# Block-diagonal autocorrelation attention with a quantised feed-forward: weighted products added to key products on VectorE for the second heads, ninth weight unit rounded behind them

## The edit

For the second heads VectorE adds `S1[1]` into `KS[1]`, 128 x 1024 float32 twice, and TensorE takes the sum alone through the four tables. For the first heads nothing changes in tile 0. In tile 1 the product with `S1` comes first in the sum rather than last. The ninth unit (number 8) is rounded by GpSimd behind the second heads' key and held products, and TensorE transposes it behind their aggregates; VectorE takes unit 11 behind `largest_token(0)` and not ahead of the second residual. Unit 14 lands in room 6, unit 15 in room 7 and unit 16 in room 0, where before they were rooms 0, 6 and 7.

```diff
@@ -44,7 +44,7 @@
 
 
 
-GU_ROOMS = [0, 1, 2, 3, 0, 1, 2, 3, 0, 1, 4, 5, 2, 3, 0, 6, 7, 1, 4, 5, 2, 3]
+GU_ROOMS = [0, 1, 2, 3, 0, 1, 2, 3, 0, 1, 4, 5, 2, 3, 6, 7, 0, 1, 4, 5, 2, 3]
 WD_ROOMS = ["U", 0, "q2", 1, 2, "U", 0, 1]
 FIRST_EXTRA, THIRD_EXTRA = GU_ROOMS.index(GU_SLOTS), GU_ROOMS.index(GU_SLOTS + 2)
 WT_SLOTS = 12
@@ -345,6 +345,7 @@
         weights_done = sem("weights_done")
         key_prod_done = sem("key_prod_done")
         weighted_done = sem("weighted_done")
+        joined_done = sem("joined_done")
         held_prod_done = sem("held_prod_done")
         x1_done = sem("x1_done")
         stats2_done = sem("stats2_done")
@@ -642,7 +643,7 @@
             pool.wait_ge(u_swapped[1], 64)
             for words in floors(region[:, EXTRA_AT:EXTRA_AT + 2 * GU_ROOM]):
                 pool.memset(words, FLOOR).then_inc(floors_set, 1)
-            weights(9)
+            weights(8)
             key_products(1)
             held_products(1)
             full(pool, "agg", 0, 1)
@@ -1039,8 +1040,12 @@
             residual(0, 0)
             weights(10)
             weighted(1)
+            for k in range(2):
+                dve.wait_ge(weighted_done, 2 + k + 1)
+                dve.wait_ge(key_prod_done, 2 + k + 1)
+                dve.tensor_tensor(KS[1][:, k], KS[1][:, k], S1[1][:, k], ALU.add).then_inc(joined_done, 1)
             residual(0, 1)
-            weights(READY)
+            weights(READY - 1)
 
 
             def normalised(t):
@@ -1060,6 +1065,7 @@
             residual(1, 0)
             normalised(0)
             largest_token(0)
+            weights(READY)
             residual(1, 1)
             normalised(1)
             dve.wait_ge(rstd2_done, 1)
@@ -1305,17 +1311,22 @@
 
                 bank = use("agg", h, t)
                 if t == 0:
+                    if h == 0:
+                        for j in range(4):
+                            pe.wait_ge(weighted_done, j // 2 + 1)
+                            pe.matmul(bank, table(C_AGG, j), S1[h][:, j // 2, j % 2, :], start=(j == 0), stop=False)
                     for j in range(4):
-                        pe.wait_ge(weighted_done, 2 * h + j // 2 + 1)
-                        pe.matmul(bank, table(C_AGG, j), S1[h][:, j // 2, j % 2, :], start=(j == 0), stop=False)
-                    for j in range(4):
-                        pe.wait_ge(key_prod_done, 2 * h + j // 2 + 1)
-                        mm = pe.matmul(bank, table(C_AGG, j), KS[h][:, j // 2, j % 2, :], start=False, stop=(j == 3))
+                        if h == 0:
+                            pe.wait_ge(key_prod_done, j // 2 + 1)
+                        else:
+                            pe.wait_ge(joined_done, j // 2 + 1)
+                        mm = pe.matmul(bank, table(C_AGG, j), KS[h][:, j // 2, j % 2, :], start=(h == 1 and j == 0), stop=(j == 3))
                 else:
+                    pe.wait_ge(weighted_done, 2 * h + 2)
+                    pe.matmul(bank, const[:, C_SUM:C_SUM + P], S1[h][:, 1, 0, :], start=True, stop=False)
                     for j in range(4):
                         pe.wait_ge(held_prod_done, 2 * h + j // 2 + 1)
-                        pe.matmul(bank, table(C_AGG, j), US[h][:, j // 2, j % 2, :], start=(j == 0), stop=False)
-                    mm = pe.matmul(bank, const[:, C_SUM:C_SUM + P], S1[h][:, 1, 0, :], start=False, stop=True)
+                        mm = pe.matmul(bank, table(C_AGG, j), US[h][:, j // 2, j % 2, :], start=False, stop=(j == 3))
                 filled(mm, "agg", h, t)
 
             def spread(bank, columns):
```

## What the kernel has to compute

```python
# attention: Q = layernorm(x), K = V = context; per channel, 8 heads of 128 channels, L = 256
corr = ifft(fft(q) * conj(fft(k))).real          # circular correlation over the sequence
w, idx = top_k(corr, 11); w = softmax(w)
out = sum_i w_i * v[min(idx_i + pos, L - 1)]     # gather, clamped at the last position
x = x + tanh(g_xattn) * out
# feed-forward: layernorm, rmsnorm, tokens rounded to 8 bits
q, s = quant_act(rms(layernorm(x)) * w_rms)
Wq, ws = quant_w(W)                              # row maximum, W / scale rounded to -127..127
h = silu(q @ Wgq.T * s * wsg) * (q @ Wuq.T * s * wsu)
out = quant(h) @ Wdq.T * s2 * wsd
x = x + tanh(g_ffn) * out
```

## The kernel as it stood

| what | value |
|---|---|
| time before, median of 3 (lowest to highest) | 186.71 us (184.99 to 188.03) |
| the profiled execution's own time | 186.72 us |
| its span, slowest core (core 4); all cores | 184.2 us; 180.4 to 184.2 us |
| busy: PE, VectorE, ScalarE, GpSimd | 149.7, 152.1, 111.0, 120.2 us |
| chain that ended last, by engine | PE 40%, DVE 33%, DMA 8% |
| chain, line L1310 in the stretch 72.5 to 76.0 us | 3.44 us |
| chain, line L1313 in the stretch 76.0 to 80.1 us | 4.16 us |
| chain, lines L1317 and L1318, 80.1 to 85.4 us | 4.20 and 1.06 us |

### One profiled run, no edit

The page is one execution under the profiler, slowest core; times in us unless marked ns, Lnnn a source line. Parts: engine busy times, 40 slices in busy tenths (PEclk is TensorE's granted clock), DMA queues, the critical chain, the costliest instruction groups (busy, mean ns, idle before and its releaser), DMA issues.

```text
span 184.2 us, 2933 instructions; the slowest of 8 cores (180.4 to 184.2 us)
## 1 busy us (share of the span) xinstructions
PE 149.7 (81%) x1061; PEld 106.5 (58%) x1061; DVE 152.1 (83%) x232; ACT 111.0 (60%) x145; POOL 120.2 (65%) x119
## 2 busy tenths in 40 slices
PE   0374699389797799996069999999999877999993
PEld 0121675147543345442057998999777645789893
DVE  0379989999999985958899779999997899999363
ACT  2054428971429374403189799998579798737560
POOL 1010994649996899990549879999987606068800
PEclk9999789969998789988756999999999999999999
DMA  4999997496954999999976931789998080000131
GB/s 140 262 313 309 341 354 247 123 351 221 297 123 153 333 287 325 308 299 319 327 272 207 301 147 35 277 305 311 304 311 300 10 299 4 0 4 28 32 114 57
DMA packets 8780, 40.28 MB, mean 219 GB/s; under 512 B 1346, under 2 KB 3522, under 8 KB 5056
## 3 DMA queue, kind: packets, MB, share of 16 engines
q1 hardware_dynamic: 8768, 40.11, 67.5%
HBM read 37.49 MB, written 1.05 MB: 209 GB/s over the span
## 4 chain that ended last, share of the span: by engine, by line
PE 40%; DVE 33%; DMA 8%; issue 6%; ACT 5%; POOL 4%; SPq 2%; DVEq 0%; POOLq 0%
DVE am L873 13%; PE work L1418 11%; PE work L1374 7%; DMA raw<-in_wgu 4%; PE work L1317 4%; DMA xl<-in_x 4%; PE work L1281 3%; PE work L1301 3%; PE slots L1232 3%; DVE region L1091 3%; POOL stage L581 2%; PE work L1313 2%; DVE region L1162 2%; PE work L1250 2%; DVE region L1118 2%
## 5 line engine op out<-in xcount | busy, mean ns | idle before, releaser
L684 ACT ACTIVATE wT<-slots 128x2048 bf16<-128x2048 int8 (+1 forms) x22 | 40.0, 1857 | 16.1 <-PE slots L1232 16.1
L873 DVE TENSOR_REDUCE am<-raw 128x2 f32<-128x2050 f32 (+2 forms) x20 | 47.4, 2372 | 1.6 <-DMA raw<-in_wgu 0.8
L581 POOL TENSOR_SCALAR stage<-raw,rw 128x1024 int8<-128x1024 f32 x31 | 34.3, 1120 | 13.9 <-DVE rw L896 13.3
L1374 PE MATMUL work<-region,wT 128*128 128x256 bf16 (+1 forms) x352 | 42.2, 278 | 1.1 <-ACT region L833 1.1
L1374 PEld LDWEIGHTS work<-region,wT 128*128 128x128 bf16 (+1 forms) x352 | 34.9, 100 | 6.7 <-ACT region L833 1.9
L1418 PE MATMUL work<-region 128*128 128x128 bf16 x352 | 24.0, 220 | 1.3 <-ACT region L846 1.3
L1418 PEld LDWEIGHTS work<-region 128*128 128x128 bf16 x352 | 20.6, 98 | 4.7 <-ACT region L846 2.3
L873 DVE TENSOR_REDUCE am<-region 128x2 f32<-128x2050 f32 (+1 forms) x9 | 22.7, 2520 | 0.1
L1250 PE MATMUL work<-region,const 128*128 128x512 f32 x28 | 14.6, 665 | 9.6 <-DMA const<-in_fwd 7.5
L733 ACT ACTIVATE region<-work 128x512 f32<-128x512 f32 x14 | 8.2, 595 | 16.9 <-PE work L1250 12.4
L695 ACT ACTIVATE region<-slots 128x2048 bf16<-128x2048 int8 x8 | 15.0, 1871 | 5.5 <-PE slots L1238 5.5
(11 more groups left out here) (126 smaller groups left out, 252.6 us busy)
## 6 DMA issues: line engine op xcount, KB each, us to landing
raw<-in_wgu SPq DMA_DIRECT2D x15, 1024.0 KB, 9.9
raw<-in_wd SPq DMA_DIRECT2D x5, 1376.0 KB, 7.6
region<-in_wgu SPq DMA_DIRECT2D x6, 1024.0 KB, 12.6
region<-in_wd SPq DMA_DIRECT2D x3, 1376.0 KB, 10.0
region<-in_ctx SPq DMA_DIRECT2D x2, 512.0 KB, 7.4
xl<-in_x SPq DMA_DIRECT2D x2, 512.0 KB, 7.7
region<-region SPq DMA_DIRECT2D x4, 256.0 KB, 3.6
out<-xl SPq DMA_DIRECT2D x7, 128.0 KB, 1.8
```

The lines of the kernel that those rows point to most:

```text
L581: pool.tensor_scalar(to[:, g * D:(g + 1) * D], raw_gu(u)[:, g, :], rw[:, u, g:g + 1], QMAX, ALU.mult, ALU.mult).then_inc(rounded_by_pool, 1)
L684: act.activation(wT[:, u % WT_SLOTS].rearrange("p g (b e) n -> p (g b) e n", e=QUAD)[:, 0:blocks], slot_bytes(at, 0, blocks), ACT.Copy).th ...
L873: dve.tensor_reduce(am[:, u, 0:n], src, AX_X, ALU.max, apply_absolute_value=True).then_inc(row_max_done, 1)
L1374: mm = pe.matmul(bank[0:n, g * L:(g + 1) * L], w, qT[:, k, :], start=(k == 0), stop=(k == NK - 1))
```

## Measured

The kernel now needs 1.0% more time.

The changed kernel took 187.92 us (median of 4 runs, 187.54 to 189.6), the kernel before 186.05 us in its 4 runs. The ratio is 1.0101, 95% interval 1.0054 to 1.0148: slower by 1.9 us, where 185.0 us was forecast. The profiled execution took 189.6 us; its cores' spans are 182.7 to 187.1 us, core 3 the slowest. The times given here are medians of all runs of a kernel, while the ratios leave out executions in which some cores were granted a lower clock than the others.

The account below looks back on a forecast made before the run. TensorE bounded the stretch; freed of about 4 us, it yields to VectorE, whose 4.31 us idle less 2.35 us additions gives 1.96 us. After small waits, 186.7 - 1.7 = 185.0 us, range 183.4 to 186.8 us.

Parts of the forecast that it names:

- the price of the addition: VectorE's two additions of 128 x 1024 cost 1.17 us each, as one product of that size, 2.35 us in all.
- its way to a slower end: Before the token transposes: SBUF additions beside GpSimd take 1.75 us each, TensorE's clock stays low; 187.2 us, no separate chance.
- The other half of that slower case: TensorE's longer idle time before the token transposes keeps its clock low into the first gate/up products; no separate size.
- the forecast gain of 1.96 us: VectorE's last residual starts 1.96 us earlier: 4.31 us of idle time gone, 2.35 us of additions added.
- TensorE frees about 4 us, and VectorE becomes the limit: Up to the last aggregate, TensorE loses 3.60 us of products and about half of 1.04 us; VectorE then limits.
- The wait for GpSimd's key products: VectorE's second addition waits for the second key product, started near 66.3 us, ended at 71.0 us; costs 0.1 us.
- GpSimd's end of the stretch: GpSimd's rounding of unit 11 ends as the variance is ready and costs 0.1 to 0.3 us.
- The later loads cost nothing, and the difference is carried to the end: Units 14 and 16 load later behind about 12 us of queued work; the gain carries through gate/up to the end.
- The moved units were taken as nearly harmless: Moved transposes take about half of 1.04 us from TensorE's stretch; unit 11's rounding costs 0.1 to 0.3 us.

## Afterwards

### Why the prediction was wrong

**The main cause.** The change made the kernel 1.0101 times as long (187.92 us against 186.05 us) because the two additions, with both operands in SBUF, ran beside GpSimd's held products: they took 4.62 to 6.51 us, 5.3 us on average over the cores, and not 2.35 us. The additions put into the kernel before by themselves, with the four products taken away and no weight unit moved, gave 1.0104. Making GpSimd wait until they were done gave 2.36 us for the two on core 4 and made the changed kernel 2.3 us faster on the same chip (196.64 against 198.9 us, at a granted clock of about 0.81). The table products that the additions were to spare TensorE were no longer what the time hung on.

**The step that failed** is the price of the addition, 2.35 us for two in the prediction's sum. It was taken from a product of the same size, 1.17 us each. That product reads one operand from PSUM, and it ran undisturbed beside GpSimd's key products. An addition of that size with its second operand in PSUM cost 2.35 us for two beside the same held products, and GpSimd kept its 4.69 us. With both operands in SBUF, and GpSimd at work, the pair took 4.63 us on core 4 and GpSimd's held products 6.62 us. The prediction named this contention as its way to a slower end, but priced it at 1.75 us an addition and left it out of the sum; the average measured is 2.6 us. The single instructions show why 1.75 us was too little: an addition issued while a GpSimd product was under way waited until it had ended. On core 4 the first addition took 1.34 us and the second 3.36 us, on core 3 they took 3.20 and 3.36 us, where one alone takes 1.18 us and a held product alone 2.34 us.

The other half of that slower case, a clock kept low by TensorE's longer idle time, did not cost anything on core 4. TensorE idled 12.12 us ahead of the token transposes and not 7.29 us, but the first sixteen gate/up matmuls took 3.09 us after and 3.23 us before.

**The sum with the measured term.** The prediction took VectorE's path to its last residual, left out the idle time and added the additions. On core 4 VectorE needed 17.98 us from its first product to its last residual before, 4.31 us of it idle, so 13.67 us of work. Add 4.63 us for the additions and the 0.31 us gap in front of them: 18.61 us; the trace after shows 18.60 us. That it meets so closely is in part luck: the centring of tile 0 took 1.98 us and not 1.75 us, and instructions that now follow each other without idle time overlap by about as much in all. Over the eight cores the same sum is 17.50 - 4.06 + 5.27 + 0.31 = 19.02 us, and the traces show 19.19 us. With 2.35 us and no gap core 4 would have needed 16.02 us, the forecast gain of 1.96 us. The form of the sum was right; the additions were mis-sized by 2.3 us on core 4 and 2.9 us on average, and the 0.31 us that VectorE waits for its own last product had been put at nothing.

**TensorE frees about 4 us, and VectorE becomes the limit.** This held. On core 4 the last aggregate ended at about 80.2 us, against about 85.4 us before; counted from VectorE's first product that is 4.3 us earlier. VectorE had no idle time ahead of any residual on any core. VectorE's share of the chain rose from 33% to 46%. That is also why the mis-sized term counted in full: on an engine that had just become the limit nothing hides it.

**The wait for GpSimd's key products.** The prediction had GpSimd start them near 66.3 us on core 4 and VectorE lose 0.1 us waiting for the second. They started at 64.83 us and ended at 69.5 us, before VectorE could begin its second addition, so that wait didn't occur. Miss and effect are both small.

**GpSimd's end of the stretch.** The prediction gave 0.1 to 0.3 us to GpSimd's rounding of unit 11, now behind the last residual. On core 4 the way from the last residual to the token rounding took 6.73 us after and 6.40 us before: GpSimd was still rounding unit 11 when the variance was ready. 0.33 us, close.

**The later loads cost nothing, and the difference is carried to the end.** This held: from the token rounding to the end the cores needed 91.6 us on average before and 91.5 us after.

**The moved units were taken as nearly harmless.** In the changed kernel the traces show no net cost. Its stretch from VectorE's products to the token rounding took 25.9 us on average, and 25.95 us where the units stayed in place. In that stretch the parts cancel: without the moves the two additions took 5.8 us on average and not 5.3 us, as GpSimd's key products came later, while the way from the last residual to the token rounding was 0.3 us shorter. The times themselves can't settle it (1.0104 and 1.0159 against the kernel before, the second with an interval of 0.9982 to 1.0337).

By themselves, without the additions and with all the table products, the moved units made the kernel slower (1.0054, interval 1.0018 to 1.0091, at a granted clock of 0.81): VectorE idled 4.98 us and then did unit 11 behind that wait, and not inside it.

**How much the idea was worth.** With the additions reading the weights' spectrum in PSUM in place of the weighted products, at 2.35 us for two, the kernel took 196.38 us, 2.0 us below the kernel before beside it (198.38 us), at a granted clock of 0.81. With the full computation and GpSimd waiting the ratio was 0.9926. Both are at the low clock, where the products taken away are worth 4.38 us and not 3.60 us. What either gives at the clock of the measured result wasn't run. An estimate from the 2.3 us that the wait brought is 187.9 - 2.3 = 185.6 us, hardly below the 186.05 us of before.

### What to carry to other kernels

Before work goes to VectorE, look where the operands of the instruction that lends its price lie, and what GpSimd does at that moment: a price read from an instruction with a PSUM operand didn't hold here for one with two SBUF operands beside a busy GpSimd, and GpSimd paid as well. As an estimate from these traces, allow for each such instruction up to the length of the GpSimd instruction that it may find under way (here 2.34 us). If both must be in SBUF, put the instruction where GpSimd stands idle or make GpSimd wait; here a wait of 2.4 us on GpSimd took 2.3 us off the whole time. And place movable work inside a wait of its engine, not behind it.

### What the runs showed of the hardware

Two float32 instructions of VectorE over 128 x 1024 elements took 2.35 us (2.48 us once) with one operand in PSUM beside a busy GpSimd, 2.36 us with both in SBUF and GpSimd idle, and 4.52 to 6.69 us with both in SBUF and GpSimd busy, over the four profiles of kernels with such additions. GpSimd's two products of that size took 4.66 to 4.70 us, and 5.62 to 6.70 us beside such additions. The Trainium skill, "GPSIMD Engine Reference", section 1 Specifications, says that GpSimd's SBUF interfaces are shared with VectorE and that two SBUF inputs on VectorE contend there; these traces agree, with the numbers above.

Who loses how much depends on who is under way first. On core 4 of the changed kernel the additions lost 2.3 us and the held products 1.9 us, on core 3 they lost 4.1 us and 0.9 us. The single instructions fit turns of whole instructions. On each of the 32 cores of the four profiles the longer addition took 3.36 to 3.41 us, 2.2 us above the 1.18 us of one alone; the other took 1.23 to 3.36 us, by how much of a GpSimd product it had still to wait for. Each held product took either 2.34 to 2.36 us, as alone, or 3.32 to 3.41 us, about 1 us more.

The trace of the kernel before had a sign of it. The centring of each tile (L1052) reads two large operands from SBUF, and GpSimd's rounding of weights (L581) reads SBUF too. Core 4:

```profile
78.47 4.41 POOL L581 TENSOR_SCALAR stage<-region,rw 128x1024 int8<-128x1024 f32 x4
...
82.20 1.75 DVE L1052 SCALAR_TENSOR_TENSOR region<-xl,cols,region 128x1024 f32<-128x1024 f32 x1
...
87.42 1.27 DVE L1052 SCALAR_TENSOR_TENSOR region<-xl,cols,region 128x1024 f32<-128x1024 f32 x1
...
87.59 1.68 POOL L654 TENSOR_TENSOR cols<-cols,minus_half 128x2 f32<-128x2 f32 x1 [4.71 <-DVE cols L1051]
```

The centring of tile 0 began while GpSimd was still rounding and took 1.75 us. That of tile 1 began while GpSimd stood still and took 1.27 us; the small GpSimd instruction that started during it took 1.68 us, where the next of its form took 0.69 us. With the change the two centrings took 1.98 and 1.60 us.
